# A transformer block with experts on one core: weight loads first in SyncE's step, residual rows ahead of the output chain, maxima's transfers in two chunks

## The edit

SyncE issues the load of the post weights (`load_wp`, weights and rows) first in its step, ahead of the wait for the parts and of the first half of their stores. GpSimd computes `resid` ahead of the output chain. ScalarE issues the two transfers of the maxima in two slots in place of one.

```diff
 SLOTS_A:
-    "max row": 4, "max lanes": 7, "h out": 7,
+    "max row": 4, "even lanes": 7, "odd lanes": 9, "h out": 7,
 SLOTS_F:
-    "max row": 7, "context out": 7, "max lanes": 9, "relu 0": 9,
+    "max row": 7, "context out": 7, "even lanes": 8, "odd lanes": 10, "relu 0": 9,
 SyncE:
+                if f.post == 'f':
+                    load_wp(u - 1 - UA, (m + 1) % 2, (m + 3) % RING)
                 if f.stack:
                     sp.wait_ge(s_parts, a + 1)
                     alone(sp)
                     ge(sp, s_stack, 32 * (a - 1))
                     store(n, 0)
-                if f.post == 'f':
-                    load_wp(u - 1 - UA, (m + 1) % 2, (m + 3) % RING)
-                if f.stack:
                     store(n, 1)
 GpSimd:
+                if f.post == 'f':
+
+                    pool.wait_ge(s_wp, 32 * (w - UA + 1))
+                    ge(pool, s_xh2, w)
+                    alone(pool)
+                    g.tensor_tensor(resid[:], at(h2, f.wb), bc(rows[:, (m + 3) % RING, R_OB - 1]), ALU.add).then_inc(s_resid, 1)
                 if f.tail == 'f':
...
                         g.tensor_tensor(y[:], o1[:], at(x, f.tb), ALU.add).then_inc(s_fin, 1)
-                if f.post == 'f':
-
-                    pool.wait_ge(s_wp, 32 * (w - UA + 1))
-                    ge(pool, s_xh2, w)
-                    alone(pool)
-                    g.tensor_tensor(resid[:], at(h2, f.wb), bc(rows[:, (m + 3) % RING, R_OB - 1]), ALU.add).then_inc(s_resid, 1)
 ScalarE:
-                    if due(f.maxrow, "max lanes", c):
-                        act.wait_ge(s_mrow, q + 1)
-                        for o in range(2):
+                    for o in range(2):
+                        if due(f.maxrow, ("even lanes", "odd lanes")[o], c):
+                            if o == 0:
+                                act.wait_ge(s_mrow, q + 1)
                             act.dma_start(qst[(m + 1) % RING][P // 2 * o + SLOTS:P // 2 * o + LANES],
                                           mrow[2 * PAIRS * o:2 * PAIRS * (o + 1)]).then_inc(s_mld, 16)
```

More of the change, by code:

```diff
@@ L76 @@
     "out": 13, "x turn": 14,
-    "x norm": 0, "context": 1, "max row": 4, "max lanes": 7, "h out": 7, "context out": 11, "q out": 11,
+    "x norm": 0, "context": 1, "max row": 4, "even lanes": 7, "odd lanes": 9, "h out": 7, "context out": 11, "q out": 11,
     "k out": 12, "x out": 14,
@@ L86 @@
     "q, k": 10, "hidden 1": 10, "out": 15, "ffn 0": 15, "ffn 1": 15,
-    "context": 1, "x out": 4, "max row": 7, "context out": 7, "max lanes": 9, "relu 0": 9, "q out": 11,
+    "context": 1, "x out": 4, "max row": 7, "context out": 7, "even lanes": 8, "odd lanes": 10, "relu 0": 9, "q out": 11,
     "k out": 13, "relu 1": 13,
```

## What the kernel has to compute

```python
h = _layernorm(x) * (1 + ca) + sa
x = x + ga * attn(h)                       # 16 attention units
h = _layernorm(x) * (1 + cb) + sb
# gate: top 2 of 4 experts by mean token; for each picked expert:
def _encoder_layer(x, iw, ib, ow, ob, l1w, l1b, l2w, l2b, n1w, n1b, n2w, n2b):
    ...                                    # q, k, v; softmax(q k / scale) v -> o
    o = o @ ow.T + ob
    x = _layernorm(x + o, n1w, n1b)
    ff = jax.nn.relu(x @ l1w.T + l1b) @ l2w.T + l2b
    return _layernorm(x + ff, n2w, n2b)
x = x + gb * sum(gate_weight * expert_out) # 32 expert units
```

## Baseline

| what | value |
|---|---|
| time, median of 3 runs | 929.32 us (929.32 to 929.95) |
| the profiled execution: its time, its span | 927.94 us, 926.1 us |
| busy: PE, DVE, ACT, POOL | 84%, 77%, 69%, 60% |
| mean granted TensorE clock | 0.978 of full speed |
| PE busy between 600 and 800 us (200 us) | 188.93 us |
| PE ps_t waiting for DVE nmax, whole span | 56.4 us in 132 waits |
| ACT prob waiting for PE ps_t, whole span | 113.1 us in 157 waits |
| ScalarE's two issues of the maxima's transfers (L666), one step | 0.63 and 0.62 us |

### Profiler output for the unedited kernel

How to read it: one execution, slowest core, us unless ns; L and a number is a source line. 1 busy time by engine, 2 the same in 40 slices (tenths; PEclk the granted TensorE clock), 3 DMA queues, 4 the chain that set the end, 5 groups by cost and what they waited for, 6 DMA issues and landing times.

```text
span 926.1 us, 27217 instructions
## 1 busy us (share of the span) xinstructions
PE 780.1 (84%) x8012; PEld 430.1 (46%) x8012; DVE 715.9 (77%) x1794; ACT 634.8 (69%) x1350; POOL 552.0 (60%) x829
## 2 busy tenths in 40 slices
PE   1378788888878788799999999999999999998973
PEld 0123343343434344455555555655655655554552
DVE  3187999998878789688888888788788788797531
ACT  1216778787767677677877877877877877877740
POOL 4655667676644334356666666666666657655454
PEclk9999999999989999899999999999999999999996
DMA  6943342433433345556656656756656657654210
GB/s 189 318 127 109 115 128 91 138 94 114 125 95 117 116 138 154 175 169 179 197 176 185 206 162 189 208 159 193 200 157 200 197 151 205 191 159 139 87 56 6
DMA packets 189942, 141.55 MB, mean 153 GB/s; under 512 B 9508, under 2 KB 178596, under 8 KB 189876
## 3 DMA queue, kind: packets, MB, share of 16 engines
q1 hardware_dynamic: 187604, 139.43, 50.0%
q10 hardware_dynamic: 2272, 1.31, 0.5%
HBM read 99.50 MB, written 40.42 MB: 151 GB/s over the span
## 4 chain that ended last, share of the span: by engine, by line
POOL 34%; issue 26%; PE 19%; DVE 13%; POOLq 3%; DMA 2%; ACT 2%; SPq 0%; DVEq 0%; ACTq 0%
DVE nmax L824 6%; PE ps_c L925 5%; PE ps_t L951 4%; POOL parts L547 4%; POOL rem L546 4%; POOL z L594 2%; POOL z L593 2%; PE ps_m L1040 2%; POOL resid L613 2%; POOL h2t L587 2%; POOL h2t L588 2%; PE ps_f L1055 2%; POOL rstd_r L540 2%; PE ps_s L955 1%; POOL z L602 1%
## 5 line engine op out<-in xcount | busy, mean ns | idle before, releaser
L824 DVE TENSOR_REDUCE nmax<-ps_s 128x2 f32<-128x512 f32 x768 | 504.7, 681 | 86.5 <-PE ps_s L955 84.3
L651 ACT ACTIVATE prob<-ps_t 128x512 f32<-128x512 f32 x768 | 429.8, 600 | 119.7 <-PE ps_t L951 113.1
L951 PE MATMUL ps_t<-qst,kst 64*128 64x256 bf16 x1536 | 267.2, 276 | 61.9 <-DVE nmax L824 56.4
L955 PE MATMUL ps_s<-kst,qst 64*128 64x256 bf16 x1536 | 274.6, 282 | 9.3 <-DVE nmax L824 5.3
L925 PE MATMUL ps_c<-prob,vx 128*32 128x256 f32 x3072 | 210.3, 392 | 0.0
L951 PEld LDWEIGHTS ps_t<-qst,kst 64*128 64x128 bf16 x1536 | 97.4, 94 | 237.6 <-DVE nmax L824 110.9
L925 PEld LDWEIGHTS ps_c<-prob,vx 128*32 128x32 f32 x3072 | 83.0, 110 | 68.4 <-issue 31.7
L955 PEld LDWEIGHTS ps_s<-kst,qst 64*128 64x128 bf16 x1536 | 96.6, 95 | 24.2 <-DVE nmax L824 14.1
L546 POOL TENSOR_TENSOR rem<-qk,parts 128x512 f32<-128x512 f32 x48 | 55.8, 1162 | 51.9 <-ACT parts L708 51.9
L1055 PE MATMUL ps_f<-y1T,wp 128*128 128x256 f32 x256 | 73.1, 410 | 5.9 <-ACT hid L685 4.6
L533 POOL TENSOR_TENSOR veps_f<-mv_f,epsc 128x2 f32<-128x2 f32 x32 | 6.2, 195 | 114.6 <-DVE mv_f L763 114.6
(11 more groups left out here) (129 smaller groups left out, 1150.9 us busy)
## 6 DMA issues: line engine op xcount, KB each, us to landing
qst<-qk_s SPq DMA_DIRECT2D x48, 512.0 KB, 3.9
kst<-qk_s SPq DMA_DIRECT2D x48, 512.0 KB, 5.1
wp<-wp_d SPq DMA_DIRECT2D x32, 579.0 KB, 4.2
qk_s<-parts SPq DMA_DIRECT2D x96, 192.0 KB, 2.0
qk_s<-parts SPq DMA_DIRECT2D x96, 128.0 KB, 2.0
rows<-row_d SPq DMA_DIRECT2D x32, 384.0 KB, 4.7
wq<-wq_d SPq DMA_DIRECT2D x32, 193.0 KB, 3.0
mod<-mod_s SPq DMA_DIRECT2D x16, 384.0 KB, 7.3
```

Source lines behind the costliest of these rows:

```text
L651: a.activation(prob[:, c % 8], ps_t[c % 2][:], ACT.Exp, scale=SCALE).then_inc(s_exp, 1)
L824: ve.tensor_reduce(nmax[:, (m if c >= LAG else m + 1) % 2, :, j], ps_s[c % 2][:].rearrange("p (t k) -> p t k", t=NT), AX.X, ALU.max, negat ...
L951: scored = te.matmul(ps_t[c % 2][:, t * S:(t + 1) * S], kst[m][rows_o, r, t * P:(t + 1) * P], qst[m][rows_o, r], start=True, stop=True)
L955: last = te.matmul(ps_s[c % 2][:, t * S:(t + 1) * S], qst[i][rows_o, r, t * P:(t + 1) * P], kst[i][rows_o, r], start=True, stop=True)
```

## Forecast, written ahead of the run

TensorE was taken to set the expert phase's pace, except at step boundaries, where VectorE waits for GpSimd. Thirteen waits give 17.5 us, the long one perhaps 2.5 us, the transfers about nothing: together 20 us, so 909.3 us, range 901 to 918 us.

## On the chip

Run time went down by 1.0%.

The changed kernel took 919.06 us (median of 6 runs, 917.69 to 921.0) against 928.64 us before: ratio 0.990, 95% interval 0.988 to 0.991, about 9.5 us saved where 20 us were forecast.

What follows compares the result with a forecast made beforehand.

Steps and rivals of the forecast that it cites:

- the price of one wait: Expert phase: 1.70 us per wait, 0.35 us coming back as a new wait, 1.35 us staying; thirteen give 17.5 us.
- the transfers, put at nothing: ScalarE: the maxima's two transfers in separate slots shift its issue time, about nothing, since it waits for TensorE anyway.
- the addition of the residual rows behind GpSimd's output chain: Expert pair ends: VectorE stands still for GpSimd, 26.2 us in 14 waits; the maxima come late and TensorE waits.
- the boundary that was read for the forecast: TensorE, output projection to scores of slot 2: 7.75 us with the wait, 6.05 us at a neighbouring boundary without.
- GpSimd's reciprocal root for the next norm: Becomes the next limit: some 0.35 us sooner, at 606.45, while VectorE's use falls at 606.09; about 0.35 us comes back.
- the weights and rows must be loaded ahead of the stores: The weights that the moved addition needs are issued before the stores that stood in front of them; no size given.
- a way to a slower kernel: First maxima transfer, 0.63 us of issue ahead of an exponential TensorE needs: 30 us over 48 steps, 939 us; slower 0.05.
- the long wait of 6.3 us near the end: The longest of VectorE's waits for GpSimd's addition of the residual rows, 6.3 us: removing it saves perhaps 2.5 us.

## Review

### Why the time fell by half of the forecast

The forecast was 909.3 us, 20 us less than before; the kernel took 919.1 us. The main cause of the gain: moving the residual rows' addition and loading its rows early together take away VectorE's wait of 26 us in 14 steps. With only these two, and the maxima's transfers left in one slot, the kernel took 916.0 us, 13 us less than before (ratio 0.982 to 0.989). The transfers' first half, put ahead of an exponential, took about 3 to 4 us back. Two steps of the forecast failed above all: the price of one wait, 1.35 us where 0.88 us came back, and the transfers, put at nothing where they took about 3 us. Below, a long step is one that contained the wait and a short step one that did not; a boundary runs from TensorE's output projection to its scores of slot 2 in the next step.

- That the addition of the residual rows behind GpSimd's output chain makes VectorE, and with it TensorE, wait: right. With the change there is no such wait left, and the boundary that was read for the forecast fell from 7.75 to 6.44 us.
- That each wait is worth 1.35 us: too much, and the largest miss. It was 1.70 us, the difference of one boundary with the wait and one without (7.75 and 6.05 us), less 0.35 us that GpSimd's root for the next norm would take back. The 1.70 us held more than the wait: VectorE has a pause of 0.37 us at that boundary, with no releaser in the trace, and the pause stayed after the change. The waits are of two kinds in turn, and next door, without that pause, the boundary was 7.23 us, only 1.18 us above 6.05 us. With both moves and the transfers in one slot the long steps fell from 18.12 to 17.00 us and from 17.69 to 17.04 us, 1.12 and 0.65 us, 0.88 us in the mean. The 24 steps of units 23 to 47, with 12 such waits, became 10.3 us shorter where 16.2 us were reckoned.
- That GpSimd's reciprocal root for the next norm becomes the next limit and takes some 0.35 us of each wait back: near it in the mean, but not alike at the two kinds. In the run with both moves and the transfers in one slot the cheaper boundary fell by 1.20 us (7.23 to 6.03 us) and its step by 0.65 us: VectorE waited 0.43 us for the root there, and TensorE then 0.48 us for VectorE. The dearer one fell by 1.31 us and its step by 1.12 us, as VectorE's pause leaves the root more time to finish: at the one such boundary without the pause TensorE waited 0.45 us and the step fell by 0.75 us. So 0.55 and 0.19 us came back behind the boundary. That the boundary which was read fell by 1.31 us, next to the 1.35 us of the forecast, is luck: what remained there is the pause and not the root. No run isolates the root: with it computed before the split of q and k the waits for it went, but VectorE was slowed and the kernel took 936.3 us.
- That the weights and rows must be loaded ahead of the stores for the moved addition: right, but the forecast gave no number for it. Alone this order did nothing (927.5 us against 927.5 us before, ratio 0.997 to 1.002); without it the moved addition waited for its rows in every step, and the kernel with the transfers in one slot took 923.1 us instead of 916.0 us. Worth 7 us, it is more than half of the two moves' gain. The Trainium skill, page "DMA: Bandwidth & Descriptors", section "Rules for kernel authors", says to issue a transfer early and to wait on it late; this case agrees, with 18.3 us of waits for the rows between 420 and 840 us where the issue stayed late.
- That the two slots of the maxima's transfers are worth about nothing, because ScalarE waits for TensorE anyway: wrong, and the other step that failed. That ScalarE idles elsewhere does not make it free in slot 9. Its exponential there started 0.22 us late behind the 0.62 us issue, and each short step grew by 0.22 us. Added alone to the kernel before, the two slots cost 2.6 us in 24 steps of the trace; the kernel took 930.6 us, a ratio of 1.000 to 1.003, hardly clear of the noise. With the first transfer behind that exponential, still in two slots, the kernel took 915.7 us, as with one slot. The forecast did name this mechanism, as a way to a slower kernel, but at 30 us, ten times its size: most of the 0.62 us fell under the exponential before, and only steps that TensorE paced paid.
- That the long wait of 6.3 us near the end is worth some 2.5 us: from the last but one residual addition to the end 38.3 us became 36.6 us, so 1.6 us. The addition came 4.6 us earlier (13.78 us after its forerunner before, 9.16 us after), but the root for the next norm stood behind the output chain and VectorE waited 2.06 us for it (after the change):

```profile
896.02 0.60 DVE L770 TENSOR_SCALAR xh<-x,mv_r,rstd_r 128x128 f32<-128x128 f32 x2 [2.06 <-POOL rstd_r L539]
```

The sum: 16.2 us reckoned for 12 pairs of steps, 5.9 us less because the waits were cheaper than the one read, 2.7 us taken back by the transfers, leaves the 7.6 us that the trace shows there. The last steps, from unit 47 on, add 3.5 us, with the thirteenth wait (1.30 us) and the long one in them. The start was 2.9 us longer in this trace, with no cause shown. That makes the 8.2 us between the two spans (926.1 and 917.9 us); the medians are 9.6 us apart. The timed gap between the transfers in one and in two slots is 3.1 us by the medians and 4.3 us by the ratios, with intervals of some 3 us; the trace's 2.7 us in 24 steps is the safer figure.

### What to carry to other kernels

Where a wait recurs with the loop's period, read what it costs at every copy of it, not at the first, and look for what else the dearest copy holds: here one was worth 1.12 us and the next 0.65 us, and the one that was read had a pause in it that stayed. An engine that waits a lot in the sum can still be late at one instruction, so look at the one behind which a transfer's issue is put. And an operation moved earlier needs its data earlier: moving the addition alone was worth 6 us and loading its rows early alone nothing, and the two together 13 us.

### What the runs showed of the hardware

VectorE's normalisation of 128x128 float32 slows where GpSimd works beside it. The last norm (`h<-xh`), nanoseconds least, median and most between 420 and 840 us, before and after the change:

```profile
L770 DVE TENSOR_SCALAR h<-xh,mv_f,rstd_f x50: 332/341/655, 424.1 to 836.2; 128x128 f32<-128x128 f32 x50
```

```profile
L770 DVE TENSOR_SCALAR h<-xh,mv_f,rstd_f x50: 339/718/780, 427.0 to 831.5; 128x128 f32<-128x128 f32 x50
```

The moved addition now runs on GpSimd in just that time (for example 613.08 to 613.82 us, beside a norm from 612.66 us on), while before GpSimd sat idle until the norm was done. Where the moved addition came late because of its rows, the median was 338 ns again. The Trainium skill, page "SBUF — State Buffer", section "Who interferes with whom", states that VectorE and GpSimd share a pair of ports, that instructions such as this one can take both, and that the second to issue then waits for the whole of the other; the trace agrees that it slows, from 341 to 718 ns beside a GpSimd addition of 736 ns, but does not show which of the two waited. Here it cost nothing that was seen, as VectorE idled for TensorE soon after (0.66 us). With both moves, the transfers in one slot and GpSimd's root ahead of its split of q and k, it fell on the boundary: the cast of the maxima there went from 182 to 842 ns in the median, the two normalisations behind it from 0.60 to 1.01 us, and the kernel took 936.3 us instead of 916.0 us.

An issue of a transfer on ScalarE took 0.62 to 0.64 us, and the exponential that stands behind it in ScalarE's order did not start while it went on: 611.53 + 0.63 is 612.16 us, and the exponential began at 612.32 us. One that stands ahead of it is not held: before the change the issue ran from 612.83 to 613.46 us, and the exponential ahead of it began at 613.15 us.
